# First mixture of a two-layer gated cross-attention model: gate bias on VectorE, the experts' bias term inside the sum, stack memsets released later

## The diff under test

The gate logits are made without the product of a row of ones and the bias row; VectorE adds the bias, which a new DMA has spread over the partitions. The transposes of the combine weights move behind layer 3 of step 0, and their product with `b3` behind layer 3 of step 1, where VectorE adds it to `acc0`; steps 0 and 1 write `acc0` instead of adding to it. The early pieces move by one step, to steps 2 to 15. GpSimd's memsets wait for the transposed weights instead of the update of `x`.

```diff
+FIRST_EARLY = 2
+BIAS_STEP = 1
@@ SyncE
+            sp.dma_start(gate_bias[:, :], a["rows"][:, 2 * D:2 * D + E0].to_broadcast([P, E0])).then_inc(ffn0_loaded, 16)
@@ GpSimd
-            pool.wait_ge(x_new, 2)
+            pool.wait_ge(cwT_kept, 2)
             for s in range(SLOTS):
                 nc.gpsimd.memset(kstack[s][MASK_ROW:P, :, :].bitcast(F32), 1.0).then_inc(kones_done, 1)
@@ TensorE
             for t in range(NT):
-                pe.matmul(PS[6][:, t * E0:(t + 1) * E0], xT[:, t * P:(t + 1) * P], gwT[:, :], start=True, stop=False)
-                mm = add_row(PS[6][:, t * E0:(t + 1) * E0], rows[:, 2 * D:2 * D + E0], E0)
+                mm = pe.matmul(PS[6][:, t * E0:(t + 1) * E0], xT[:, t * P:(t + 1) * P], gwT[:, :], start=True, stop=True)
@@ TensorE, ahead of the steps: the transposes of cw and the products with b3
-            pe.wait_ge(cw_done, 1)
...
-            pe.wait_ge(cwT_kept, 2)
...
+            def turn_weights():
+                pe.wait_ge(cw_done, 1)
...
+            def weigh_biases():
+                pe.wait_ge(cwT_kept, 2)
...
             for s in range(NS):
                 if s + 2 < NS:
                     layer1(s + 2)
                 if s + 1 < NS:
                     layer2(s + 1)
                 layer3(s)
-                if s == 0:
+                if s == BIAS_STEP - 1:
+                    turn_weights()
+                if s == BIAS_STEP:
+                    weigh_biases()
+                if s == FIRST_EARLY:
                     pe.wait_ge(b3_kept, 2)
...
-                if 1 <= s <= EARLY:
-                    b, piece = divmod(s - 1, 2 * KC)
+                if FIRST_EARLY <= s < FIRST_EARLY + EARLY:
+                    b, piece = divmod(s - FIRST_EARLY, 2 * KC)
@@ VectorE, routing
-            link(nc.vector.tensor_reduce(top0[:, :], logits, AX, ALU.max))
-            nc.vector.tensor_tensor(probs[:, :, :], logits, bc(top0[:, :], E0), ALU.subtract).then_inc(gate_sub, 1)
+            dve.wait_ge(ffn0_loaded, 112)
+            link(nc.vector.tensor_tensor(probs[:, :, :], logits, gate_bias[:, :].unsqueeze(1).to_broadcast([P, NT, E0]), ALU.add))
+            link(nc.vector.tensor_reduce(top0[:, :], probs[:, :, :], AX, ALU.max))
+            nc.vector.tensor_tensor(probs[:, :, :], probs[:, :, :], bc(top0[:, :], E0), ALU.subtract).then_inc(gate_sub, 1)
@@ VectorE, steps
+            def add_biases():
+                for j, (t0, nt) in enumerate(HALVES):
+                    dve.wait_ge(b3_done, j + 1)
+                    dve.wait_ge(l3_kept, BIAS_STEP + j)
+                    part = acc0[:, t0:t0 + nt, :].rearrange("p t d -> p (t d)")
+                    nc.vector.tensor_tensor(part, part, PS[6 + j][:, 0:nt * P], ALU.add).then_inc(b3_kept, 1)
...
+                if s > BIAS_STEP:
+                    dve.wait_ge(b3_kept, min(s - BIAS_STEP, 2))
...
+                    if s < 2:
+                        ins = nc.vector.tensor_scalar(acc0[:, t0 + t, :], src, coef, None, ALU.mult)
...
+                if s == BIAS_STEP - 1:
+                    keep_weights()
+                if s == BIAS_STEP:
+                    add_biases()
```

More of the change, by code:

```diff
@@ L164, in build @@
         gwT = sb("gwT", [P, E0], scope=one)
+        gate_bias = sb("gate_bias", [P, E0], scope=one)
         b12 = sb("b12", [P, 2, E0], scope=one)
@@ L679, in _ @@
             pe.wait_ge(xT_done, 4)
-            pe.wait_ge(ffn0_loaded, 96)
+            pe.wait_ge(ffn0_loaded, 112)
             for t in range(NT):
-                pe.matmul(PS[6][:, t * E0:(t + 1) * E0], xT[:, t * P:(t + 1) * P], gwT[:, :], start=True, stop=False)
-                mm = add_row(PS[6][:, t * E0:(t + 1) * E0], rows[:, 2 * D:2 * D + E0], E0)
+                mm = pe.matmul(PS[6][:, t * E0:(t + 1) * E0], xT[:, t * P:(t + 1) * P], gwT[:, :], start=True, stop=True)
             mm.then_inc(gate_done, 1)
@@ L740, in _ @@
             layer2(0)
-            pe.wait_ge(cw_done, 1)
[L742 to L745, removed]
-            pe.wait_ge(cwT_kept, 2)
[L747 to L750, removed]
+            def turn_weights():
+                pe.wait_ge(cw_done, 1)
+                for j, (t0, nt) in enumerate(HALVES):
+                    for t in range(nt):
+                        mm = pe.transpose(PS[6 + j][0:E0, t * P:(t + 1) * P], cw[:, t0 + t, :], ident[:, :])
+                    mm.then_inc(cwT_done, 1)
+            def weigh_biases():
+                pe.wait_ge(cwT_kept, 2)
+                for j, (t0, nt) in enumerate(HALVES):
+                    for t in range(nt):
+                        mm = pe.matmul(PS[6 + j][:, t * P:(t + 1) * P], cwT[:, (t0 + t) * P:(t0 + t + 1) * P], b3[:, :], start=True, stop=True)
+                    mm.then_inc(b3_done, 1)
             for s in range(NS):
@@ L1064, in _ @@
                     relu2(s + 1)
-                if 1 <= s <= EARLY and (s - 1) % (2 * KC) < KC:
-                    keep_k1((s - 1) // (2 * KC), (s - 1) % (2 * KC), PS[7])
+                if FIRST_EARLY <= s < FIRST_EARLY + EARLY and (s - FIRST_EARLY) % (2 * KC) < KC:
+                    keep_k1((s - FIRST_EARLY) // (2 * KC), (s - FIRST_EARLY) % (2 * KC), PS[7])
             norm_parts(2)
@@ L1310, in _, with keep_weights @@
             nc.vector.tensor_tensor(cw[:, :, :], cw[:, :, :], pick0[:, :, :], ALU.add).then_inc(cw_done, 1)
[L1311 to L1317, removed]
+            dve.wait_ge(cw_done, 1)
+            def keep_weights():
+                for j, (t0, nt) in enumerate(HALVES):
+                    dve.wait_ge(cwT_done, j + 1)
+                    nc.vector.tensor_copy(cwT[:, t0 * P:(t0 + nt) * P], PS[6 + j][0:E0, 0:nt * P]).then_inc(cwT_kept, 1)
+            def add_biases():
+                for j, (t0, nt) in enumerate(HALVES):
+                    dve.wait_ge(b3_done, j + 1)
+                    dve.wait_ge(l3_kept, BIAS_STEP + j)
+                    part = acc0[:, t0:t0 + nt, :].rearrange("p t d -> p (t d)")
+                    nc.vector.tensor_tensor(part, part, PS[6 + j][:, 0:nt * P], ALU.add).then_inc(b3_kept, 1)
             def keep_k2(b, c, psum):
@@ L1328, in _ @@
                     dve.wait_ge(l3_kept, s - 1)
+                if s > BIAS_STEP:
+                    dve.wait_ge(b3_kept, min(s - BIAS_STEP, 2))
                 for t in range(nt):
-                    ins = nc.vector.scalar_tensor_tensor(out=acc0[:, t0 + t, :], in0=PS[4 + s % 2][:, t * P:(t + 1) * P],
-                                                         scalar=cw[:, t0 + t, s // 2:s // 2 + 1], in1=acc0[:, t0 + t, :],
-                                                         op0=ALU.mult, op1=ALU.add)
-                ins.then_inc(l3_kept, 1)
-                if 1 <= s <= EARLY:
-                    b, piece = divmod(s - 1, 2 * KC)
+                    src, coef = PS[4 + s % 2][:, t * P:(t + 1) * P], cw[:, t0 + t, s // 2:s // 2 + 1]
+                    if s < 2:
+                        ins = nc.vector.tensor_scalar(acc0[:, t0 + t, :], src, coef, None, ALU.mult)
+                    else:
+                        ins = nc.vector.scalar_tensor_tensor(out=acc0[:, t0 + t, :], in0=src, scalar=coef, in1=acc0[:, t0 + t, :],
+                                                             op0=ALU.mult, op1=ALU.add)
+                ins.then_inc(l3_kept, 1)
+                if s == BIAS_STEP - 1:
+                    keep_weights()
+                if s == BIAS_STEP:
+                    add_biases()
+                if FIRST_EARLY <= s < FIRST_EARLY + EARLY:
+                    b, piece = divmod(s - FIRST_EARLY, 2 * KC)
                     if piece == KC:
```

## The program it belongs to

```python
x = x + tanh(g_xattn[0]) * L0_xattn(layernorm(x), ctx)      # first attention
x = x + tanh(g_ffn[0])   * L0_ffn(layernorm(x))             # first mixture
x = x + tanh(g_xattn[1]) * L1_xattn(layernorm(x), ctx)      # second attention
x = x + tanh(g_ffn[1])   * L1_ffn(layernorm(x))

def L0_ffn(x):                                               # 8 experts, top 2
    probs = softmax(x @ gate_w.T + gate_b)
    cw = the two largest probs of a token at their experts, 0 elsewhere
    out = 0
    for e in range(8):
        h = relu(x @ w1[e] + b1[e])
        h = relu(h @ w2[e] + b2[e])
        out = out + cw[:, e] * (h @ w3[e] + b3[e])
    return out
```

## Baseline

| | |
|---|---|
| time, median of 3 runs | 764.71 us (759.21 to 766.63) |
| profiled execution, its own time | 760.77 us |
| its span | 759.1 us, mean granted clock 0.925 |
| TensorE busy | 697.5 us (92%) |
| VectorE busy | 441.5 us (58%) |
| ScalarE busy | 343.1 us (45%) |
| GpSimd busy | 240.7 us (32%) |
| chain that ended last | TensorE 85%, VectorE 8%, DMA 2%, ScalarE 2% |

### One profiled run, no edit

How to read it: one execution, slowest core, us unless ns; L and a number is a source line. 1 busy time by engine, 2 the same in 40 slices (tenths; PEclk the granted TensorE clock), 3 DMA queues, 4 the chain that set the end, 5 groups by cost and what they waited for, 6 DMA issues and landing times.

```text
span 759.1 us, 16694 instructions
## 1 busy us (share of the span) xinstructions
PE 697.5 (92%) x6193; PEld 515.1 (68%) x6193; DVE 441.5 (58%) x948; ACT 343.1 (45%) x515; POOL 240.7 (32%) x209
## 2 busy tenths in 40 slices
PE   4979999898799779999999999999999999998695
PEld 3559898887566534777777777777777778554242
DVE  3465655203445669566666666666676677224877
ACT  2325554311145330555565555655566555341252
POOL 3123221001411020445465455554555550000222
PEclk9989999679599975999999999999999999996898
DMA  8627877300029601577677776777767762200000
GB/s 239 212 88 248 283 259 237 122 1 1 0 72 254 190 0 43 137 206 202 178 212 201 211 196 180 210 200 214 194 172 219 208 164 70 87 1 0 1 0 24
DMA packets 40154, 108.86 MB, mean 143 GB/s; under 512 B 6525, under 2 KB 8106, under 8 KB 40122
## 3 DMA queue, kind: packets, MB, share of 16 engines
q1 hardware_dynamic: 33210, 83.25, 41.2%
q0 software_dynamic: 6912, 25.17, 8.6%
HBM read 82.62 MB, written 25.72 MB: 143 GB/s over the span
## 4 chain that ended last, share of the span: by engine, by line
PE 85%; DVE 8%; DMA 2%; ACT 2%; issue 1%; SPq 1%; ACTq 0%
PE bank L813 13%; PE bank L793 12%; PE wide L806 11%; PE wide L631 7%; PE wide L732 7%; PE wide L728 7%; PE bank L673 4%; PE bank L604 3%; PE bank L617 3%; PE wide L934 3%; PE bank L800 2%; DVE mx L1363 2%; PE wide L708 2%; PE bank L700 2%; PE bank L693 2%; ACT p L1077 1%
## 5 line engine op out<-in xcount | busy, mean ns | idle before, releaser
L1363 DVE TENSOR_REDUCE mx<-bank 112x1 f32<-112x512 f32 x384 | 237.9, 683 | 109.9 <-PE bank L793 109.8
L1077 ACT ACTIVATE p<-wide 128x896 f32<-128x896 f32 x192 | 165.8, 915 | 64.6 <-PE wide L806 62.2
L793 PE MATMUL bank<-kstack,qm 97*112 97x512 f32 x384 | 164.5, 477 | 2.7 <-DVE q L1357 1.4
L806 PEld LDWEIGHTS wide<-qs,kstack 128*128 128x128 f32 x768 | 114.4, 194 | 17.4 <-ACT p L1077 3.7
L806 PE MATMUL wide<-qs,kstack 128*128 128x224 f32 x768 | 117.1, 277 | 1.6 <-ACT p L1077 1.6
L813 PE MATMUL bank<-p,V 128*32 128x168 f32 (+1 forms) x2304 | 110.6, 297 | 0.5 <-ACT p L1077 0.3
L813 PEld LDWEIGHTS bank<-p,V 128*32 128x32 f32 x2304 | 78.6, 109 | 32.1 <-issue 21.6
L793 PEld LDWEIGHTS bank<-kstack,qm 97*112 97x112 f32 x384 | 67.8, 185 | 35.0 <-issue 21.5
L515 POOL TENSOR_TENSOR k<-kf,zero 128x512 fp32r<-128x512 f32 x40 | 41.4, 1036 | 148.7 <-ACT kf L1083 148.7
L631 PE MATMUL wide<-p0T,ctxn 108*128 108x64 f32 x448 | 59.7, 296 | 4.3 <-DMA ctxn<-in_ctxn 1.9
L631 PEld LDWEIGHTS wide<-p0T,ctxn 108*128 108x128 f32 x448 | 57.4, 211 | 7.5 <-issue 7.5
(11 more groups left out here) (173 smaller groups left out, 799.7 us busy)
## 6 DMA issues: line engine op xcount, KB each, us to landing
kstack<-k_rows SPq DMA_DIRECT2D x144, 256.0 KB
ctxT<-in_ctxT SPq DMA_DIRECT2D x32, 768.0 KB, 5.7
k_rows<-k POOLq DMA_DIRECT2D x48, 512.0 KB, 3.3
ctxn<-in_ctxn SPq DMA_DIRECT2D x16, 756.0 KB
w<-in_w SPq DMA_DIRECT2D x3, 512.0 KB
f<-in_f SPq DMA_DIRECT2D x2, 768.0 KB
kstack<-mask_rows SPq DMA_DIRECT2D x48, 8.0 KB
qs<-negmT SPq DMA_DIRECT2D x48, 1.0 KB
```

The lines of the kernel that those rows point to most:

```text
L793: pe.matmul(psum[0:PQ, :], q, kstack[s][0:MAX_ROW, pair // 2, c * 512:(c + 1) * 512], start=True, stop=True).then_inc(m1_done, 1)
L806: mm = pe.matmul(wide[slot][:, g // 2, (g % 2) * QCOLS:(g % 2 + 1) * QCOLS], kstack[s][:, g, t * P:(t + 1) * P], qs[s][:, g, :, :], start= ...
L1077: nc.scalar.activation(p1[t % 4][:, :, :], wide[slot][:, :, 0:2 * QCOLS], ACT.Exp, scale=SCALE1).then_inc(exp1_done, 1)
L1363: nc.vector.tensor_reduce(mx3[:, pair, c:c + 1], MB[m % 3][0:PQ, :], AX, ALU.max).then_inc(m1_kept, 1)
```

## On the chip

The kernel now needs 1.4% less time.

| | before | after |
|---|---|---|
| time, median | 765.21 us (759.21 to 766.63, 4 runs) | 752.29 us (750.52 to 754.99, 4 runs) |
| ratio | | 0.9858, 95% interval 0.9814 to 0.9902 |
| profiled execution, span | 760.77, 759.1 us | 752.85, 751.2 us |

The kernel is 1.4% faster, 7.5 to 14.2 us by the interval. Runs of one kernel lie 1% apart in this table and up to 2.2% in the later runs (757.70 to 774.58 us for the kernel before), so the cause is read from stretches of the profile: each begins where the chain of waits passes a named operation. A run more than 1.5% above the fastest of its kernel counts as slow; ratios and intervals leave such runs out, the medians do not. "Update" is VectorE's addition of the first attention to the second half of `x`.

The account below looks back on a forecast made before the run. One chain bounds the time: VectorE's update and layer norm, TensorE's gate, VectorE's routing, sixteen TensorE-busy expert steps. Terms -3.4 - 3.8 - 1.5 - 1.0 + 0.8 = -8.9 us from 764.71; forecast 754.5 us, range 748 to 760.

Parts of the forecast that it names:

- The memset's collision: Second-half layer norm after the update: three operations take 4.25 us against 0.87 beside GpSimd's memsets; releasing these later gives -3.4 us.
- the strongest way to a slower kernel: Steps 1 to 4: memsets stall VectorE 5.2 us, bank hand-over stalls TensorE every step after; about 768 us, slower 0.03.
- Seven bias products: Gate on TensorE: seven bias products of two passes, 0.54 us each, go from the chain, -3.8 us.
- VectorE's addition would be hidden: Routing after the gate: VectorE's added operation lies behind layers 1 and 2 of the first steps; no cost given.
- The bias block: Ahead of the expert steps, holds TensorE 4.0 us; products return inside steps, at most 1.3 + 1.8 us, waits hidden: -1.5 us.
- a clock that rises earlier: TensorE's clock around the expert steps: an earlier rise may give 1 us more, entered as -1.0 us.
- The early key piece behind the last expert step: End of the steps: its product of 1.14 us and two evictions hold the next layer norm back, about +0.8 us.

## Looking back

### Why the prediction was right

**The outcome.** 754.5 us was forecast, in a range of 748 to 760, from a gain of 8.9 us. The kernel took 752.29 us, ratio 0.9858 (interval 0.9814 to 0.9902), a median 12.92 us lower. The main cause is a shorter way from the first attention's update of `x` to the queries of the second attention, 83.36 us before and 73.10 after: 3.4 us from layer norm scalings that no longer stand behind a memset, 4.3 us from seven bias products gone, 3.6 us from the bias block inside the steps, less 1.0 us at the end of the steps.

**The memset's collision.** The prediction read the 4.25 us of three scalings, against 0.87 in the next layer norm, as a collision with GpSimd's memset, -3.4 us. It was that: the stretch that holds them fell by it, and with the old release put back alone the scalings took 4.26 us again, ending with the memset. Of the 3.39 us by which the stretch then grew, 2.55 were left at the next queries, since the clock rose sooner behind that gate (mean 0.84 in the next stretch, against 0.79). With the release put back and the scalings written as scalar_tensor_tensor they took 0.88 us beside the same memset. So tensor_scalar from SBUF to SBUF waits for a running memset, and so did a tensor_copy from SBUF to SBUF, 2.35 us long instead of 0.19; operations that read PSUM, tensor_tensor (0.22 us), tensor_reduce (0.21 us), reciprocals (0.18 us) and the norm's statistics (0.68 and 0.31 us for three) did not. This also decides against the strongest way to a slower kernel that the prediction named, memsets that stall the products of the steps: tensor_scalar from PSUM took 0.87 us for three beside the memset in its new place.

The Trainium skill, "SBUF — State Buffer", section "Who interferes with whom", says that VectorE shares one pair of SBUF ports with GpSimd, that copies and tensor_scalar can use it in a faster mode where their operands allow it, and that the second to come then "fully blocks" until the first is done, while an operation with two SBUF inputs meets only those GpSimd instructions that read SBUF. This case agrees on each point that it shows: 3716 ns for the blocked scaling, 0.88 us for three of the two-input form beside a memset, which only writes.

**The gate.** Seven bias products were put at 0.54 us each, -3.8 us; they cost 4.26 us, 0.61 each, and put back alone 4.24. The term was short by 0.5 us: at one granted clock (0.50, the 1.2 GHz level, in all three gates) a pass took 0.265 us in the alternating gate and 0.226 in the plain one, so the bias products also slowed the products between them. Why they do was not tried. That VectorE's addition would be hidden holds: TensorE ran 12.19 us without a gap behind the gate.

The Trainium skill, "TensorE: Matmul & The Clock Gate", section "LDWEIGHTS (loading the stationary operand)", says that a weight load takes its time by columns and not by rows. The trace before agrees: two loads of a single row of weights took 0.50 us, as two loads of 128 rows beside them did. So a product with one row is not cheap; the slower neighbours are not in it.

**The bias block.** It was put at -1.5 us for waits and work in the shadow of the steps and -1.0 us for a clock that rises earlier, 2.5 together. It gave 3.58: TensorE's waits of 1.21 us are gone, and its busy time for the same 50 products fell by 2.37 us, at a mean clock of 0.79 instead of 0.70. The term too small is the clock's, and the clock did not do what the prediction had in mind. It rose no sooner: 5.2 to 6.1 us after the end of the gate in the three profiled kernels that have the block ahead of the steps, 3.5 to 6.1 us in the five that have it inside. What changed is that it no longer fell back. Before, TensorE waited 0.30 us for the combine weights and, with the clock by then at 1.00, 0.91 us for their transposed copy. From about 211.0 to 214.3 us the clock was at 0.50 again, and the three layers that ran there took 1.78, 1.28 and 1.21 us, where products of the same shapes took 0.86, 0.65 and 0.89 at 1.00: by estimate 1.87 of the 2.37 us. With the block put back alone the stretch took 15.69 us at a mean clock of 0.71, with 1.61 us of waits and the same fall to 0.50, although the idle time ahead of the gate stayed short (2.62 us, as after the change, against 6.01 before). The fall stands in all three kernels with the block ahead of the steps and its waits, and in none of the five without these waits. So the move saves the waits and a second time at the low clock; whether the waits alone bring the fall, or also the transposes and bias products that stand together there, no run separates.

**The end of the steps.** The early key piece behind the last expert step was put at +0.8 us. The steps became 0.97 us longer; 0.19 of that lies at their start, where the first pair of products took 1.05 us instead of 0.86, so that 0.78 is left for the end. With the block and the pieces put back it was gone (43.77 us for the steps, against 44.73).

**What the median adds.** Undoing one part at a time gave 2.55, 4.06 and 2.53 us on the way to the queries, 9.14 of 10.26, so the parts add up but for 1.1 us. Behind the queries there is scatter: eight profiles have 31.7 to 33.2 us from the first query product to the first exponentials, and 458.1 to 460.6 us from there to the end; what the changed kernel seems to lose there, 0.84 and 1.08 us, lies inside that. The 0.84 us are those of sixteen query products, 8.65 us instead of 7.81; the kernel before with nothing but the added tile and load had 9.27. Ahead of the update the profiles scatter by 6.7 us, in part with the waits for the context's transfers, which is more than any one part gives. So the nearness of the median is in part luck: the sum of -8.9 us leads from 764.71 to 755.8 us, and the forecast of 754.5 took 1.3 us more without a term; the way to the queries fell by 10.26 us, the profiled execution by 7.92, the median by 12.92. The kernel before with only the added tile and load took 0.9974 (0.9936 to 1.0012) of the time of before: if the load helps there, it is by little, and that stays open.

### What to carry to other kernels

When one VectorE operation is ten times longer than its equals, look for a GpSimd instruction that ends at the same moment; then move that instruction to where VectorE reads PSUM, or write the operation in a form that does not wait. Work that has to wait for another engine (here transposes and products of a bias) is better placed between steps that keep TensorE busy: here that saved 1.21 us of waits and 2.37 us of busy time at the same products, most of it because the clock no longer fell back. Read the clock in short windows; the mean of a stretch does not tell a late rise from a fall. Where the runs scatter by more than one part of a change is worth, compare the stretches between named operations in the traces, not the medians.

### What the runs showed of the hardware

A memset on 32 partitions alone is enough to hold up a VectorE operation on 128, and a small copy too: 56 elements a row waited 2.2 us. The same scaling with its second factor as a broadcast tensor passes a running memset, at 0.29 us a tile. Each product with a single row of weights that adds into the same result made the gate 0.61 us longer, against 0.45 us for a plain gate product with 128 rows, at the same granted clock. TensorE's granted clock, which had reached 1.00, was back at 0.50 behind a wait of 0.91 us, though TensorE was busy again when it fell: one product of 512 columns, in two passes, took 1.78 us there, 0.86 at 1.00.
